# Swapping the sides of the experts' second product, with w1 in two buffers, and reordering VectorE's first step

### What does this kernel compute?

```python
# x [4, 512, 128], Q and K [16, 64, 128], VO [16, 128, 128], wg [128, 8],
# w1 [8, 128, 512], b1 [8, 512], w2 [8, 512, 128], b2 [8, 128], all float32
xn = layernorm(x)
def attention(x):
    xq = einsum('btd,hrd->bthr', x, Q)
    xk = einsum('bud,hrd->buhr', x, K)
    scores = einsum('bthr,buhr->bthu', xq, xk) / sqrt(dim)
    attn = softmax(scores, axis=3)
    return einsum('bthu,bud,hde->bte', attn, x, VO)
def experts(x):            # top-1 of 8 experts, capacity 320 tokens for each
    combine, dispatch = top1_gate(tokens, wg, capacity)
    dispatched = einsum('sec,sm->ecm', dispatch, tokens)
    h = relu(einsum('ecm,emf->ecf', dispatched, w1) + b1[:, None, :])
    expert_out = einsum('ecf,efm->ecm', h, w2) + b2[:, None, :]
    return einsum('sec,ecm->sm', combine, expert_out)
return x + attention(xn) + experts(xn)
```

### Which lines change?

The second product of an expert takes w2 as the stationary side and the hidden values as the moving one, so that its result (128 features x 320 tokens) stands transposed. ScalarE copies it out with b2 as a bias for each partition, TensorE transposes it back in three pieces, and VectorE copies these out. b2 is transposed with b1 instead of being loaded broadcast. w1 has two buffers. At the start VectorE copies the identity first, and the low parts of the direct queries and of the projected queries come later; SyncE lays out the high queries first; the transposes of W's parts 2 and 3 (heads 9 to 16) move from ahead of the first step into steps 1 and 2, their copies into steps 2 and 3.

```diff
@@ -137,8 +137,10 @@
...
         b1_raw = eo[0][0:E * NF, 0, :]
+        b2_raw = eo[0][E * NF:E * NF + E, 0, :]
+        results = o_sb[1][:, 0:CAP]
         b1_sb = sb("b1_sb", [P, E, NF])
-        b2_sb = sb("b2_sb", [P, E, D])
+        b2_sb = sb("b2_sb", [P, E])
@@ -167,7 +169,9 @@
             return [SCbank[0], SCbank[2]] if isinstance(s.n, int) and s.n == HEADS - 1 else [OUT[0][:, :], OUT[1][:, :]]
-        EOUT = [M[1], OUT[1]]
+        RESULT = [OUT[1][:, 0:CAP], M[1][:, 0:CAP]]
+        EOUT = OUT[0]
@@ -306,6 +313,8 @@
                     quad = end
+        WEIGHTS_IN = {(0, 1): 2, (0, 2): 3}
+        WEIGHTS_BEHIND = {(0, 2): 2, (0, 3): 3}
@@ -382,18 +391,13 @@
                 if a6.real() and a6.at_least(8):
                     load_w(a6)
-            def load_w1(e):
-                if not (isinstance(e, int) and e == 0):
-                    sp.wait_ge(w1_ok, e)
-                sp.dma_start(w1_cur[:, :], w1_v[:, bass.ds(e, 1), :].rearrange("m o f -> m (o f)")).then_inc(w1_in, 16)
+            def load_w1(e, q):
+                if not (isinstance(e, int) and e < 2):
+                    sp.wait_ge(w1_ok, e - 1)
+                sp.dma_start(w1_cur[q][:, :], w1_v[:, bass.ds(e, 1), :].rearrange("m o f -> m (o f)")).then_inc(w1_in[q], 16)
...
-            def load_b2(half):
-                e = slice(half * (E // 2), (half + 1) * (E // 2))
-                sp.dma_start(b2_sb[:, e, :], b2[e, :].rearrange("(o e) m -> o e m", o=1).to_broadcast([P, E // 2, D]))\
-                  .then_inc(bias_in, 16)
@@ -412,22 +416,25 @@
...
                     load_rows(e + 2, q)
-                    load_w1(e + 2)
+                    load_w1(e + 2, q)
+                if behind and second:
+                    sp.wait_ge(second_made, e)
+                    load_w2(e + 1, 1 - q)
...
-                    if second:
-                        load_w2(e + 1, 1 - q)
             queries, keys = Step(0, 2), Step(0, 3)
-            sp.wait_ge(lo_ok, 1)
+            sp.wait_ge(hi_ok, 1)
...
-                lay_out_low_queries(s, half, queries)
-            sp.wait_ge(lo_ok, 2)
+            sp.wait_ge(lo_ok, 1)
...
+            sp.wait_ge(lo_ok, 2)
+            for s, half in ((queries, 0), (keys, 1)):
+                lay_out_low_queries(s, half, queries)
@@ -436,11 +443,11 @@
...
                     sp.dma_start(b1_raw, b1.rearrange("e (n f) -> (e n) f", f=P)).then_inc(bias_in, 16)
-                    load_b2(0)
+                    sp.dma_start(b2_raw, b2).then_inc(bias_in, 16)
                 elif part == (2, 1):
-                    load_b2(1)
+                    load_w1(0, 0)
                 elif part == (2, 2):
-                    load_w1(0)
+                    load_w1(1, 1)
@@ -451,7 +458,6 @@
                         load_rows(q, q)
                 elif part == "experts":
-                    load_w1(1)
@@ -763,11 +769,15 @@
...
             project_high(Step(0, 2))
+            project_high(Step(0, 3))
+            copy_shift(Step(0, 0))
             high_rows(0)
-            copy_shift(Step(0, 0))
-            project_high(Step(0, 3))
-            w_high(2)
-            w_high(3)
+            def copy_sums(s2):
+                act.wait_ge(o_made, s2.n + 1)
+                if s2.at_least(2):
+                    act.wait_ge(y_made, 2 * (s2.n - 1))
+                act.activation(o_sb[s2.par][:, :], OUT[0][:, :], ACT.Copy).then_inc(o_ok, 1)
@@ -867,24 +877,42 @@
...
                     weights_high(1, 1)
+                    copy_sums(Step(EXPERTS_AT, -2))
+                    def take_result(e, q):
+                        act.wait_ge(second_made, e + 1)
+                        if not (isinstance(e, int) and e == 0):
+                            act.wait_ge(eo_made, e)
+                        act.activation(results, RESULT[q], ACT.Identity, bias=b2_sb[:, bass.ds(e, 1)]).then_inc(result_ok, 1)
...
-                    def two_experts_high(i):
-                        for q in range(2):
-                            act.wait_ge(hid_made, (i * 2 + q - 1) * NF)
-                            weights_high(i * 2 + q, q)
-                            rows_high(i * 2 + q, q)
-                    two_experts_high(1)
+                    def beside_round(e, q, back=True, ahead=True):
+                        if back:
+                            take_result(e - 1, 1 - q)
+                        if ahead:
+                            act.wait_ge(hid_made, (e + 1) * NF)
+                            weights_high(e + 2, q)
+                            rows_high(e + 2, q)
+                    act.wait_ge(bias_ok, 1)
+                    beside_round(0, 0, back=False)
+                    beside_round(1, 1)
...
-                    with act.Fori(2, E // 2) as i:
-                        two_experts_high(i)
+                    with act.Fori(1, E // 2 - 1) as i:
+                        for q in range(2):
+                            beside_round(i * 2 + q, q)
+                    beside_round(E - 2, 0, ahead=False)
+                    take_result(E - 2, 0)
+                    take_result(E - 1, 1)
+                    act.wait_ge(eo_made, E)
@@ -981,6 +1009,8 @@
                 dve.tensor_tensor(lo_made[s.par][:, :], proj_bank(s)[:, :], hi_made[s.par][:, :].bitcast(fp32),
                                   ALU.subtract).then_inc(lo_ok, 1)
+            dve.wait_ge(const_ok, 1)
+            dve.tensor_copy(ident_r[:, :], ident[:, :]).then_inc(const_ok, 1)
@@ -991,27 +1021,26 @@
...
             w_low(1)
-            direct_queries(0, 3)
-            dve.wait_ge(const_ok, 1)
-            dve.tensor_copy(ident_r[:, :], ident[:, :]).then_inc(const_ok, 1)
...
+            direct_keys(1, 5)
+            project_low(Step(0, 3))
+            direct_queries(0, 3)
             direct_queries(1, 4)
-            project_low(Step(0, 2))
-            project_low(Step(0, 3))
-            direct_keys(1, 5)
-            w_low(2)
...
+                if (quad, k) in WEIGHTS_BEHIND:
+                    w_low(WEIGHTS_BEHIND[quad, k])
...
-                    w_low(3)
+                    project_low(Step(0, 2))
@@ -1134,14 +1163,14 @@
                     dve.wait_ge(b1_made, 1)
                     link(dve.tensor_copy(b1_sb[:, :, :].rearrange("p e n -> p (e n)"), M[0][:, CAP:CAP + E * NF]))
-                    dve.wait_ge(bias_in, 48)
+                    dve.tensor_copy(b2_sb[:, :], M[0][:, CAP + E * NF:CAP + E * NF + E]).then_inc(bias_ok, 1)
...
-                                dve.wait_ge(eo_made, e - 1)
+                                dve.wait_ge(second_made, e - 1)
@@ -1149,29 +1178,25 @@
...
                             dve.wait_ge(eo_out[q], (e // 2) * 32)
-                        bias = b2_sb[:, bass.ds(e, 1), :]
-                        dve.tensor_tensor(eo[q][:, 0:NC - 1, :], EOUT[q][:, 0:(NC - 1) * D].rearrange("p (c m) -> p c m", m=D),
-                                          bias.to_broadcast([P, NC - 1, D]), ALU.add)
+                        dve.tensor_copy(eo[q][:, 0:NC - 1, :], EOUT[:, 0:(NC - 1) * D].rearrange("p (c m) -> p c m", m=D))
                         c0, cn = CT[-1]
-                        dve.tensor_tensor(eo[q][0:cn, NC - 1, :], EOUT[q][0:cn, (NC - 1) * D:NC * D],
-                                          bias[0:cn].rearrange("p o m -> p (o m)"), ALU.add).then_inc(eo_ok, 1)
+                        dve.tensor_copy(eo[q][0:cn, NC - 1, :], EOUT[0:cn, (NC - 1) * D:NC * D]).then_inc(eo_ok, 1)
+                    def beside_round(e, q, back=True, ahead=True):
+                        hidden(e + 1, 1 - q)
+                        if back:
+                            result(e - 1, 1 - q)
+                        if ahead:
+                            rows_low(e + 2, q)
...
-                    hidden(1, 1)
-                    rows_low(2, 0)
-                    result(0, 0)
-                    hidden(2, 0)
-                    rows_low(3, 1)
-                    result(1, 1)
+                    beside_round(0, 0, back=False)
+                    beside_round(1, 1)
                     with dve.Fori(1, E // 2 - 1) as i:
-                        hidden(i * 2 + 1, 1)
-                        rows_low(i * 2 + 2, 0)
-                        result(i * 2, 0)
-                        hidden(i * 2 + 2, 0)
-                        rows_low(i * 2 + 3, 1)
-                        result(i * 2 + 1, 1)
-                    hidden(E - 1, 1)
+                        for q in range(2):
+                            beside_round(i * 2 + q, q)
+                    beside_round(E - 2, 0, ahead=False)
@@ -1240,7 +1265,10 @@
...
                 if s.n == 0:
-                    pe.wait_ge(w_ok, 4)
+                    pe.wait_ge(direct_lo, 4)
+                for (quad, k), j in WEIGHTS_BEHIND.items():
+                    if s.n == quad * 4 + k:
+                        pe.wait_ge(w_ok, j + 1)
@@ -1280,14 +1308,11 @@
...
             direct(DIRECT_K[1], 1, 1)
+            project(Step(0, 2))
```

(90 more changed lines are left out.)

### Where does the old version spend its time?

How to read it: one execution, slowest core, us unless ns; L and a number is a source line. 1 busy time by engine, 2 the same in 40 slices (tenths; PEclk the granted TensorE clock), 3 DMA queues, 4 the chain that set the end, 5 groups by cost and what they waited for, 6 DMA issues and landing times.

```text
span 549.3 us, 10202 instructions
## 1 busy us (share of the span) xinstructions
PE 533.2 (97%) x2785; PEld 440.7 (80%) x2785; DVE 451.2 (82%) x780; ACT 410.5 (75%) x734; POOL 245.2 (45%) x206
## 2 busy tenths in 40 slices
PE   7699999999999899999999999999999999999997
PEld 6467888888887788888888888888888888888876
DVE  5989888988888544788888888888888888888884
ACT  4667887889886121688888888888888888888884
POOL 6324964888865111485333277333332423333321
PEclk9999999999999989999999999999999999999999
DMA  5884767866655643255555555455555455455510
GB/s 153 142 162 101 132 146 153 222 173 182 168 138 141 188 122 113 67 148 144 127 134 134 126 143 122 120 123 126 134 134 126 121 125 120 122 128 134 144 48 19
DMA packets 58038, 72.87 MB, mean 133 GB/s; under 512 B 8752, under 2 KB 31568, under 8 KB 58000
## 3 DMA queue, kind: packets, MB, share of 16 engines
q1 hardware_dynamic: 55232, 65.72, 47.3%
q0 software_dynamic: 2048, 5.51, 5.7%
q10 hardware_dynamic: 720, 1.18, 0.9%
HBM read 11.29 MB, written 4.72 MB: 29 GB/s over the span
## 4 chain that ended last, share of the span: by engine, by line
PE 88%; DVE 4%; DMA 3%; issue 2%; SPq 2%; ACT 1%; POOL 0%; DVEq 0%; POOLq 0%; ACTq 0%
PE OUT L1338 10%; PE OUT L1340 10%; PE OUT L1339 10%; PE M L1223 10%; PE SC L1306 10%; PE SC L1307 10%; PE OUT L1374 10%; PE OUT L1262 3%; PE M L1457 2%; PE OUT L1263 2%; PE OUT L1264 2%; PE OUT L1457 2%; DMA k_1h<-hi_made 2%; PE M L1251 1%; DVE negmax L970 1%
## 5 line engine op out<-in xcount | busy, mean ns | idle before, releaser
L598 POOL TENSOR_TENSOR acc<-acc,y_sb 128x512 f32<-128x512 f32 x62 | 125.5, 2025 | 233.4 <-ACT y_sb L802 227.3
L970 DVE TENSOR_REDUCE negmax<-M 128x1 fp32r<-128x512 f32 x256 | 170.1, 685 | 29.4 <-PE M L1223 26.2
L1083 DVE TENSOR_TENSOR p_lo<-probs,p_hi 128x1024 fp32r<-128x1024 f32 x128 | 166.4, 1300 | 24.9 <-ACT p_hi L814 24.8
L809 ACT ACTIVATE probs<-SC 128x1024 f32<-128x1024 f32 x128 | 133.1, 1040 | 61.4 <-PE SC L1307 61.3
L814 ACT ACTIVATE p_hi<-SC 128x1024 fp32r<-128x1024 f32 x128 | 133.7, 1044 | 0.0
L1306 PE MATMUL SC<-q_hh,k_hl 128*128 128x512 f32 x256 | 100.8, 394 | 0.7 <-DVE W L939 0.6
L1223 PE MATMUL M<-k_hl,q_hh 128*128 128x512 f32 x256 | 96.8, 418 | 3.7 <-DVE negmax L970 1.9
L1338 PE MATMUL OUT<-p_hi,xa 128*128 128x512 f32 x252 | 100.3, 398 | 0.0
L1307 PE MATMUL SC<-q_ml,k_1h 128*128 128x512 f32 x256 | 100.0, 391 | 0.0
L1340 PE MATMUL OUT<-p_lo,xa 128*128 128x512 f32 x252 | 99.7, 395 | 0.0
L1339 PE MATMUL OUT<-p_hi,xa 128*128 128x512 f32 x252 | 99.6, 395 | 0.0
(11 more groups left out here) (193 smaller groups left out, 596.4 us busy)
## 6 DMA issues: line engine op xcount, KB each, us to landing
q_hh<-hi_made SPq DMA_DIRECT2D x122, 128.0 KB, 2.4
q_ml<-lo_made SPq DMA_DIRECT2D x61, 128.0 KB, 2.4
k_hl<-hi_made SPq DMA_DIRECT2D x60, 128.0 KB, 2.4
k_hl<-lo_made SPq DMA_DIRECT2D x60, 128.0 KB, 2.4
k_1h<-hi_made SPq DMA_DIRECT2D x60, 128.0 KB, 2.4
w_cur<-W SPq DMA_DIRECT2D x58, 128.0 KB, 2.1
w_cur<-in_L_ffn_w SPq DMA_DIRECT2D x16, 256.0 KB, 2.9
expert_rows_in<-eo POOLq DMA_DIRECT2D x4, 320.0 KB, 5.4
```

The lines of the kernel that those rows point to most:

```text
L598: pool.tensor_tensor(acc[:, b, :, :], acc[:, b, :, :], y_sb[s2.par][:, :, :], ALU.add).then_inc(acc_ok, 1)
L809: act.activation(probs[half][:, :], SC[half][:, :], ACT.Exp, scale=SCALE)
L970: dve.tensor_reduce(negmax[s.par][:, j % 2, j // 2 * 32:j // 2 * 32 + 1], M[j % 2][:, :], AX.X, ALU.max, negate=True).then_inc(max_ok, 1)
L1083: dve.tensor_tensor(lo, probs[half][:, :], hi.bitcast(fp32), ALU.subtract).then_inc(p_lo_ok, 1)
```

### What were the times without the change?

| | before |
|---|---|
| median of 3 runs | 550.04 us (548.55 to 550.73) |
| profiled execution | 551.3 us, span 549.3 us |
| TensorE (PE) busy | 533.2 us, 97% |
| VectorE (DVE) busy | 451.2 us, 82% |
| ScalarE (ACT) busy | 410.5 us, 75% |
| GpSimd (POOL) busy | 245.2 us, 45% |
| PE on the chain that ended last | 88% of the span |

### What was predicted before the run?

TensorE was taken to set the pace in the expert stage, VectorE's serial steps at the start. 550.0 - 1.2 (stage) - 0.6 (start) - 0.5 (shorter waits) = 547.7 us, range 545.0 to 550.8.

### Faster or slower?

Change in run time: +0.81%.

| | before | after |
|---|---|---|
| median of 17 runs | 549.64 us (548.07 to 551.12) | 554.60 us (550.83 to 556.20) |
| ratio | 1 | 1.0081 (95% interval 1.0065 to 1.0096) |
| profiled execution | 551.3 us, span 549.3 us | 552.12 us, span 550.3 us |
| granted TensorE clock, mean of the profiled execution | 0.997 | 0.992 |

The changed kernel is slower by 0.8%, 5.0 us by the medians. Of the 17 executions of after, the four with a mean granted clock of 0.992 or more took 550.8 to 552.4 us, the 13 with 0.986 to 0.990 took 552.8 to 556.2 us.

What follows compares the result with a forecast made beforehand.

Steps and rivals of the forecast that it cites:

- The layouts start with the high queries and should follow: Start: layouts, whose last transfer landed at 34.86 us, should follow VectorE's earlier start of about 1.7 us.
- About 1.7 us sooner: Start, VectorE: identity copy (0.55 us) into idle time, first queries' low part (0.69 us) behind the maxima, one W step gone.
- strongest way to the other side: Expert stage: row loads behind a later result miss TensorE by 1 us in four rounds, clock falls; 553 us.
- Eight transposes cost 1.1 us in full steps: Start, TensorE: eight transposes of W move from idle time into full steps, 8 x 0.14 = 1.1 us, leaving 0.6 us gain.
- The stage gives 1.2 us: Expert stage: 2.3 us saved over eight experts, against about 1.1 us of stops in the last two, gives 1.2 us.
- eight passes: Expert stage, second product: eight passes of 320 columns at about 0.29 us each cost 2.3 us, replacing 24 passes.
- the result's transposes: Expert stage, TensorE: three transposes of each second product's result add 0.42 us.
- the two stops at the end: Last two experts: TensorE stops twice for ScalarE's copy with bias and its hand-over, about 1.1 us together.
- the wait for expert rows should stay: Expert stage: TensorE's one wait for expert rows stays, as their load now follows a result that is ready later.
- Half a microsecond more: Behind the start: shorter waits may give another 0.5 us.

### Why was the prediction wrong?

Forecast were 547.7 us, with 550.8 us as the upper end; measured were 554.6 us against 549.6 us. The main cause is the reordered start. Alone it made the kernel 0.76% slower (553.9 against 549.4 us). More than half of the loss is one dependence: with only the low part of the first laid-out queries put back ahead of the keys, the changed kernel fell from 1.0081 to 1.0030 of the time before, 2.8 us. Not all of the loss is in a trace. The traced execution of the changed kernel took 552.1 us with a mean clock of 0.992, and its expert stage began 3.0 us later than before; the median execution took 554.6 us at 0.987, and where its clock fell is not shown.

- **"The layouts start with the high queries and should follow" is the step that failed.** The layouts are the transfers that bring the projected queries and keys into the form that the matmuls take. They did start 3.5 us sooner (SyncE's first at 15.5 us against 19.0 us). But their order changed too, and the low queries became the last, issued from 22.1 us and landed at 28.4 us. VectorE waits for that landing one step earlier than for the keys': at 26.8 us it comes to the low part of step 4, which overwrites the buffer that the transfer reads. It works in order, so the maxima behind it stood too, and TensorE behind them for 2.72 us; before, the longest stop there was 0.95 us. The prediction priced only when the last layout lands, not who waits for which one. The Trainium skill, page "PSUM — Partial Sum Buffer", section "Engine vs sequencer instructions", says that VectorE's queue is strictly first in, first out; the trace agrees: nothing of VectorE started in the 1.82 us.
- **"About 1.7 us sooner" was too much.** Its three terms (the copy of the identity, the first queries' low part and a W step: 0.55, 0.69 and about 0.69 us) add up to 1.9 us. Step 1's first maxima began at 19.76 us against 20.95 us, but in two other traces with the old start they began at 20.12 and 20.39 us, and the copy of the identity took 0.23 us there instead of 0.55 us. So the gain was 0.4 to 1.2 us. Step 2's first maxima began 0.8 us later than before (29.19 against 28.38 us), and the expert stage 3.0 us later.
- **The clock at the start was left out.** TensorE stood for 2.04 us up to 18.5 us and for 2.72 us up to 29.9 us, where before no stop was over 1 us between 12 and 40 us. Behind both, the granted clock fell to the lower of its two levels, and matmuls took 0.63 us for 0.40 us. The clock averaged 0.84 and 0.83 from 20 to 30 and from 30 to 40 us, against 1.00 before. The prediction's strongest way to the other side had stops with the clock behind them, but in the expert stage and behind loads of rows.
- **"Eight transposes cost 1.1 us in full steps" was too much for TensorE's time; their whole price is not isolated.** In the trace with the low queries first, the two groups of four held TensorE for 0.35 and 0.36 us. Counted from the first matmuls of the maxima, TensorE ended its last long stop of the start 15.6 us later there, against 16.3, 16.3 and 16.6 us in three traces with the old start. So the new order gained 0.6 to 1.0 us, the transposes took 0.7 us, and the expert stage began at 173.3 us, as before. Putting the transposes between the maxima of step 1 did not make the kernel faster (1.0061 against 1.0030).
- **"The stage gives 1.2 us" was wrong: it gave none.** The swapped product with two buffers of w1, without the new start, took 549.35 us against 549.38 us. The products were sized well: 2.2 to 2.35 us for eight passes (2.3 forecast), 0.33 us for the result's transposes (0.42 forecast), and the two stops at the end took 0.62 us each (1.1 us together forecast). What failed is "the wait for expert rows should stay". It became two waits, 2.45 and 1.06 us, where the kernel before had one (2.15 us in its own trace, 1.06 us in another trace with the old product); the prediction had such misses only as its way to the other side. TensorE also waited 0.5 us for the low part of w1 and 0.2 us for a result in mid-stage. With the loads of rows ahead of the stores, and the rest as in the swap alone, both waits for rows vanished and the kernel took 545.3 us, 0.7% under before and 4.0 us under the swap alone. Without waits for rows the stage is 44.3 us with the old product (45.4 us less the wait of 1.06 us, at full clock in the trace of the new start alone) and 43.0 us with the swapped one (42.7 us, and 0.33 us behind it). By this estimate about 1.3 us is the swap's; no run had the new order of loads with the old product.
- **"Half a microsecond more" from shorter waits** has nothing in the traces behind it.

What stays open is most of 1.7 us: with the low queries first, the changed kernel still took 551.1 us, the swap alone 549.35 us. In their traces the starts are equally long to 0.2 us, and the expert stage took 47.7 against 46.3 us, with the clock down behind the wait for rows in the first (0.83 from 190 to 200 us, and the product behind the wait took 3.81 us) and not in the second (2.42 us). But the traced execution of the first had the highest mean clock of its four, 0.997; the others had 0.992 and 0.993. One candidate for what lowered it is the stop of 2.64 us that TensorE still has for the low keys at 19.5 us, since the projection that used to stand there now comes earlier and the transposes of W later. No run took that stop away, and it isn't shown.

### What carries over to other kernels?

When a row of transfers is reordered, list for each of them which in-order engine waits for its landing and when, also where the wait is only to overwrite its source; the landing of the last one says little. A load that SyncE issues behind a store inherits the wait of that store, so whatever makes the stored result later makes the load later: look at the order of issue first. Where an engine's work is moved out of its idle time, the idle time can become one longer stop, and the clock may pay for that.

### What did the runs show of the hardware?

The length of a single stop did not decide whether TensorE's clock fell. It fell behind stops of 2.04 us (start of the changed kernel) and 2.15 us (expert stage of the kernel before), and in other traces it held behind stops of 2.05 us (the new start alone), 2.64 us (the low queries put back first) and 2.45 us (the swap alone). At the start of the changed kernel, after the stop of 2.04 us that came behind shorter ones, matmuls took 0.63 us from 19.8 us on, 1.3 us after TensorE resumed. The same kernel differs in this from one execution to the next: between 0.986 and 0.994 in mean clock, and 550.8 to 556.2 us in time. And a layout of 128 KB, which lands 2.4 us after its issue as the median, took 5.6 us between 22 and 28 us, in a stretch where the DMA engines were busy throughout (a DMA share of 1.03 from 20 to 30 us), 45% of it on the queue of the loads of VO.
